# State 2 turned in both halves, and TensorE's order around the table visit, in a selective-scan kernel

### What is the reference?

```python
xz = un @ W_in[i]
xm, z = (xz[..., :E], xz[..., E:])
xm = silu(causal_conv(xm) + conv_b[i])
dbl = xm @ W_xp[i]
dt = softplus(dbl[..., :R] @ W_dt[i] + b_dt[i])
Bm = dbl[..., R:R + N]
Cm = dbl[..., R + N:]
dA = exp(dt[..., None] * A)
dBx = dt[..., None] * Bm[:, :, None, :] * xm[..., None]
h = dA_t * h + dBx_t          # scan over 4096 tokens
y = sum_n(h * C_t)
out = u + ((y + Dp * xm) * silu(z)) @ W_out[i]
```

### What does the change do?

State 2 (n = 1) goes from MIXED to TURNED: VectorE no longer makes its product for half 0, ScalarE scales 256 columns instead of 128, TensorE turns both halves, and row B of state 2 is no longer loaded in spread form. On TensorE `gate` goes from m = 5 to m = 6, behind the transposes of state 8; `step` goes from m = 6 to m = 7, half 0 behind the first and half 1 behind the second transposes of state 9, and ahead of the gathering; `var` at m = 14 goes ahead of the second transposes and the gathering. On ScalarE `half_decay` of state 10 (n = 9), which stood at m = 8, is issued at m = 6, first behind the visit.

```diff
--- before.py
+++ after.py
@@ -22,10 +22,10 @@
 
 
 
-TURNED = (3, 6, 7, 8, 14, 15)
-
-
-MIXED = (1, 12)
+TURNED = (1, 3, 6, 7, 8, 14, 15)
+
+
+MIXED = (12,)
 
 GROUP = 2
 WRING, HRING, SRING, BRING = 8, 4, 3, 3
@@ -35,13 +35,13 @@
 DECAYS_AHEAD, PRODUCT_AHEAD = 4, 2
 
 PE_AT = dict(dbl=0, turn_rows=1, conv=((1, 0, 0), (1, 0, 1), (2, 0, 2), (2, 0, 3), (3, 1, 0), (3, 1, 1), (4, 1, 2), (4, 1, 3)),
-             gate=5, step=6, turn_x=9, back=10, out=12, centre=12, var=14, first_sums=3,
+             gate=6, step=7, turn_x=9, back=10, out=12, centre=12, var=14, first_sums=3,
              first_rows=1, first_conv=((2, 0, 0), (2, 0, 1), (3, 0, 2), (3, 0, 3), (3, 1, 0), (3, 1, 1), (4, 1, 2), (4, 1, 3)))
 ACT_AT = dict(first_silu=0, first_rows=1, rows=0, turned_rows=1, sums=2, visit=5, leaky=9, turned_x=9, history=12, square=13, spread=13, rstd=14,
               scaled=((0, 6, 0), (0, 6, 1), (1, 6, 2), (1, 6, 3), (1, 7, 0), (2, 7, 1), (3, 7, 2), (3, 7, 3), (3, 8, 0),
                       (4, 8, 1), (10, 12, 0), (10, 12, 1), (10, 12, 2), (10, 12, 3), (11, 14, 0), (11, 14, 1), (11, 14, 2),
                       (12, 14, 3), (12, 15, 0), (12, 15, 1), (13, 15, 2), (13, 15, 3), (14, 1, 0), (14, 1, 1), (14, 1, 2), (14, 1, 3), (15, 3, 0), (15, 3, 1), (15, 3, 2), (15, 3, 3)),
-              visit_scaled=((8, 2), (8, 3)))
+              visit_scaled=((8, 2), (8, 3)), after_visit=9)
 DVE_AT = dict(first_normed=1, step_x=8, gated=11, residual=13, statistics=14, normed=15)
 SP_AT = dict(store_bc=4, load_x=5)
 
@@ -587,8 +587,17 @@
                         for at, h, k in AT["first_conv" if q == 0 else "conv"]:
                             if has2 and m == at and h == 0:
                                 conv(t + 2, h, k)
+                        if has1 and m == AT["step"]:
+                            step(t + 1, 0)
+                        if has3 and m == AT["var"]:
+                            var(t + 3)
                         if turn:
                             turn_back(*nxt, 1)
+                        if has1 and m == AT["gate"]:
+                            gate(t + 1, 0, has2)
+                            gate(t + 1, 1, has2)
+                        if has1 and m == AT["step"]:
+                            step(t + 1, 1)
                         if q and m < 2:
                             gather(t - 1, N - 2 + m)
                         if m == AT["first_sums"]:
@@ -599,12 +608,6 @@
                         for at, h, k in AT["first_conv" if q == 0 else "conv"]:
                             if has2 and m == at and h == 1:
                                 conv(t + 2, h, k)
-                        if has1 and m == AT["gate"]:
-                            gate(t + 1, 0, has2)
-                            gate(t + 1, 1, has2)
-                        if has1 and m == AT["step"]:
-                            step(t + 1, 0)
-                            step(t + 1, 1)
                         if has1 and m == AT["turn_x"]:
                             turn_x(t + 1, 0)
                             turn_x(t + 1, 1)
@@ -615,8 +618,6 @@
                             project(t - 1)
                         if has3 and m == AT["centre"]:
                             centre(t + 3)
-                        if has3 and m == AT["var"]:
-                            var(t + 3)
 
                 for s in range(STAGES):
                     t0, end = T0[s], T0[s] + COUNT[s]
@@ -825,9 +826,11 @@
                     for m in range(N):
                         ahead = (t, m + DECAYS_AHEAD) if m + DECAYS_AHEAD < N else (t + 1, m + DECAYS_AHEAD - N)
                         nxt = (t, m + 1) if m + 1 < N else (t + 1, 0)
+                        if has1 and m == AT["visit"] + 1:
+                            half_decay(t, AT["after_visit"])
                         if ahead[0] < end:
                             decays(*ahead)
-                        if nxt[1] not in TURNED + MIXED and nxt[0] < end:
+                        if nxt[1] not in TURNED + MIXED and nxt[0] < end and not (has1 and nxt[1] == AT["after_visit"]):
                             half_decay(*nxt)
                         if m == 0 and q:
                             keep(t - 1, N // GROUP - 1)
```

### Where does the old version spend its time?

The page is one execution under the profiler, slowest core; times in us unless marked ns, Lnnn a source line. Parts: engine busy times, 40 slices in busy tenths (PEclk is TensorE's granted clock), DMA queues, the critical chain, the costliest instruction groups (busy, mean ns, idle before and its releaser), DMA issues. The chain is left out here.

```text
span 2533.2 us, 36291 instructions; the slowest of 8 cores (2519.1 to 2533.2 us)
## 1 busy us (share of the span) xinstructions
PE 2113.4 (83%) x10745; PEld 1339.9 (53%) x10745; DVE 2193.3 (87%) x2434; ACT 2097.6 (83%) x4126; POOL 1913.4 (76%) x994
## 2 busy tenths in 40 slices
PE   3788888888888888888888888768788876899998
PEld 1455555555555555555555555544555555544432
DVE  4799999999999999999999999974999999377775
ACT  2999999999999999999999999847999986466661
POOL 0699999999999999999999999973999999200000
PEclk9899999999999999999999999988999998999999
DMA  5666667767776677667766776735666664000000
GB/s 159 144 166 157 150 159 170 167 153 162 169 167 152 160 170 167 152 160 169 166 154 158 168 166 153 164 76 116 153 158 167 159 148 108 9 1 0 1 1 17
DMA packets 79841, 335.47 MB, mean 132 GB/s; under 512 B 10632, under 2 KB 12832, under 8 KB 58912
## 3 DMA queue, kind: packets, MB, share of 16 engines
q1 hardware_dynamic: 79648, 333.17, 56.1%
HBM read 290.15 MB, written 42.99 MB: 132 GB/s over the span
## 5 line engine op out<-in xcount | busy, mean ns | idle before, releaser
L1118 POOL TENSOR_TENSOR hc<-work,bc_ring 128x1024 f32<-128x1024 f32 x640 | 1509.1, 2369 | 143.8 <-DVE work L980 140.7
L980 DVE TENSOR_TENSOR_SCAN work<-work,kept,bank 128x512 f32<-128x512 f32 x840 | 1042.9, 1263 | 81.3 <-issue 81.3
L546 PE MATMUL bank<-ident,hc 128*128 128x128 f32 x5120 | 663.1, 278 | 53.6 <-POOL hc L1118 51.2
L546 PEld LDWEIGHTS bank<-ident,hc 128*128 128x128 f32 x5120 | 586.7, 144 | 132.9 <-POOL hc L1118 81.0
L775 ACT ACTIVATE work<-dt_s,A_s 128x512 f32<-128x512 f32 x960 | 651.2, 716 | 1.6 <-POOL hc L1118 1.1
L760 ACT ACTIVATE scaled<-dtx_T,B_T 128x256 f32<-128x256 f32 (+1 forms) x1280 | 529.7, 476 | 0.0
L531 PE MATMUL bank<-ident,scaled 128*128 128x128 f32 x2240 | 331.9, 279 | 180.8 <-DVE work L980 92.8
L1108 POOL TENSOR_TENSOR bp<-dtx,bc_ring 128x512 f32<-128x512 f32 x320 | 409.9, 1281 | 61.5 <-DVEq L1070 48.5
L531 PEld LDWEIGHTS bank<-ident,scaled 128*128 128x128 f32 x2240 | 252.4, 142 | 363.6 <-ACT scaled L760 202.0
L980 DVE TENSOR_TENSOR_SCAN work<-bank,kept,bp 128x512 f32<-128x512 f32 x280 | 354.9, 1267 | 0.0
L459 PE MATMUL bank<-un,w_cv 128*128 128x512 f32 x640 | 309.8, 610 | 0.0
(11 more groups left out here) (194 smaller groups left out, 2178.6 us busy)
## 6 DMA issues: line engine op xcount, KB each, us to landing
bc_ring<-bc_rows_dram SPq DMA_DIRECT2D x158, 1024.0 KB, 7.4
bc_ring<-bc_rows_dram SPq DMA_DIRECT2D x80, 768.0 KB, 6.4
bc_rows_dram<-xp_rows SPq DMA_DIRECT2D x40, 1024.0 KB, 7.5
bc_ring<-bc_rows_dram SPq DMA_DIRECT2D x80, 512.0 KB, 4.8
XS<-in_x_dram SPq DMA_DIRECT2D x32, 256.0 KB, 7.3
work<-in_x_dram SPq DMA_DIRECT2D x2, 2048.0 KB, 19.7
XO<-in_x_dram SPq DMA_DIRECT2D x1, 2048.0 KB, 10.6
bc_ring<-in_x_dram SPq DMA_DIRECT2D x1, 2048.0 KB, 28.6
```

What stands on the lines that cost most here:

```text
L546: last = mm(y_bank[h][:, b * P:(b + 1) * P], hc[:, g % HRING, h, b * P:(b + 1) * P], ident[:, :], is_transpose=True, start=n == 0 and b == ...
L980: dve.tensor_tensor_scan(slot, decay, update, kept[:, k:k + 1] if t % NJ else zero_c, ALU.mult, ALU.add).then_inc(S["scan_done"], 1)
L1118: TT(hc[:, g % HRING, :, :], work[:, g % WRING, :, :], spread_row(t, c_row(n)).rearrange("p (o c) -> p o c", o=1).to_broadcast([P, HALVES, ...
```

### How long did it take before?

| what | value |
| --- | --- |
| time, median of three | 2537.79 us |
| the profiled execution, its time and its span | 2535.01 us, 2533.2 us |
| busy share of the span | PE 83%, DVE 87%, ACT 83%, POOL 76% |
| busy in the stretch 200 to 264 us (64 us) | PE 53.26, DVE 59.56, ACT 59.38, POOL 60.60 us |
| ACT waiting in 200 to 1600 us | 35.6 us for the variance (L426, before L680), 28.0 us for the step (L499, before L716), 24.4 us for DVE (before L785), 4.9 us for z (L448) |
| POOL waiting for DVE in 200 to 1600 us | 87.7 us (before L1118) |
| granted TensorE clock, slowest core | 0.972 of full speed |

### What happened to the run time?

New time over old: 1.0100, so slower.

The changed kernel takes 2564.68 us (median of six runs, 2558.61 to 2792.01) against 2542.75 us for the kernel before (median of six, 2535.85 to 2711.32). The ratio is 1.0100, 95% interval 1.0075 to 1.0125: it is slower by about 1%, where the prediction had it faster by 1.8%. The profiled execution took 2558.61 us with a span of 2556.5 us on core 5, against 2535.01 and 2533.2 us before. Its cores span 2547.1 to 2556.5 us (before 2519.1 to 2533.2), at a granted TensorE clock of 0.94 (before 0.97). In part of the executions of most kernels some cores had a lower granted clock and took longer, so the ratios leave out the executions in which this was worst, and beside them the text gives the lowest span that any core had in all executions of a kernel, called its lowest core: 2519.1 us before, 2546.9 us changed.

The account below looks back on a forecast made before the run. The prediction had ScalarE bind sooner than VectorE, at 48.7 us a chunk, and took a period of 49.1 us: 1.2 us less in 39 chunks is 47 us, so 2491 us, between 2468 and 2522 us.

Parts of the forecast that it names:

- the four new transposes: On TensorE, for state 2 fully turned: added work that the prediction said TensorE has room for, with no time charged.
- ScalarE's waiting: In the chunk loop: about 1.2 us a chunk in the table visit and 0.3 us for the variance.
- The removed gaps: VectorE's idle time around the table visit, before the scans of states 8 and 9: up to 2.2 us a chunk saved.
- the step sizes: VectorE waits for them because softplus comes 0.5 to 1 us later: 1.2 us a chunk taken back.
- The product of state 2: VectorE's product, 674 ns listed, is removed: some 0.6 us a chunk saved net of overlap.
- ScalarE's limit: ScalarE's chunk time: 46.8 us busy, plus 0.4, about 1.2 of visit waiting and 0.3 for the variance, 48.7 us.
- sum for VectorE: VectorE's saving in the chunk loop: 2.2 + 0.6 - 1.2 = 1.6 us a chunk.
- floor for GpSimd: The least time a chunk can take on GpSimd, put at 47.9 us.
- The rival: Transposes before z and step wait for PSUM banks, the visit grows, ScalarE loses 0.7 us a chunk: 2565 us; slower 0.09.
- The early decay of state 10: The decay in PSUM issued earlier on ScalarE: said to cost nothing, since its bank should be free by then.

### Why was the prediction wrong?

It forecast 2491 us, faster by 1.8%; the kernel took 2564.68 us and is slower by 1.0%. The steps that failed are two: the four new transposes on TensorE were counted as free, and ScalarE's waiting was put at 1.5 us a chunk where it is 3.8 us. Single parts of the change are compared below by the lowest span that any core had in all executions of a kernel, called its lowest core.

The main cause of the measured outcome is on TensorE at the start of a chunk. State 2, fully turned, puts four transposes ahead of the `dbl` matmuls (the projection of xm whose rows hold the step, B and C), and they wait until VectorE has ended the last scan of the chunk before. The early variance took away the work that stood just before them, so TensorE idles 2.1 us there in each chunk (27 waits, 57.7 us in 1400 us). In the chunk that was looked at the granted clock is then 0.54, the four matmul records of `dbl` take 3.37 instead of 1.91 us, and over the stretch ScalarE, which was as full as VectorE, waits 38.2 us to copy their rows, in 23 waits. With `dbl` moved ahead of those transposes and nothing else changed, the lowest core went from 2546.9 to 2510.3 us. With only the variance back at its old place it went to 2516.0 us. Both halves are needed: state 2 turned alone gave 2521.1 us, against 2519.1 us for the kernel before. In steps of the lowest core the whole is: 2519.1 us before; 2494.3 us with state 2 turned, the early variance and the early decay, and `dbl` ahead of the transposes; 2510.3 us with z and the step at their new places too; 2546.9 us with `dbl` behind the transposes, which is the changed kernel.

**The removed gaps.** The prediction counted 2.2 us a chunk of VectorE's idle time as going. The gaps ahead of the scans of states 8 and 9 went: idle time before those scans with no releaser fell from 61.7 to 14.6 us. But VectorE got other waits for it, 22.2 us for the step sizes (0.8 us a chunk, where 1.2 was put), 22.3 us for PSUM decays, 17.9 us for decays in SBUF and 10.7 us for `back` (D times x plus the sum over the states). The first two go with the new places of z and step: with these at their old places the traces have neither. With the 14.6 and 3.3 us for transposes that is 91 us in 27.4 chunks, 3.3 us a chunk, more than the 2.5 us before. The gap was closed where it was seen, and the scans still had to wait for ScalarE.

**The product of state 2.** The step was 0.6 us a chunk, 24 us, and the mechanism is right where TensorE's order lets it through: under the new orders, state 2 turned with `dbl` first took the lowest core from 2542.2 to 2510.3 us, though this 32 us holds whatever else the turning did. In the old orders it gave nothing that the lowest core shows (2521.1 against 2519.1 us): VectorE's idle time with no releaser before its main scans rose from 61.7 to 75.8 us, and the stretch held 446 read-outs against 445.

**ScalarE's limit.** The prediction put it at 46.8 us busy, plus 0.4, plus 1.2 of waiting in the table visit, plus 0.3 for the variance, 48.7 us, and said that this binds sooner than VectorE. Its own sum for VectorE gives the same, 50.3 less 1.6 is 48.7 us, and the period of 49.1 us that it took holds 0.4 us more, for which it gives no reason. Its floor for GpSimd, 47.9 us, adds up two groups of overlapping instructions; GpSimd's busy time as a whole was 47.2 us a chunk, and nothing in the sum hangs on it. ScalarE's busy time came out at 1295.2 us in 27.4 chunks, 47.2 us, as put. The waits were mis-sized: z and step took 63.2 us in the stretch, 2.3 us a chunk and not 1.2, and the wait for `dbl`, 1.4 us, was in no term. 47.2 and 3.8 us of idle time are the 51.0 us of the measured period. The variance's 35.6 us of waiting went, all of it where 0.3 us a chunk was kept; in its place came 38.2 us for `dbl`.

**What the sum left out.** The prediction treated TensorE as having room, 53 of 64 us busy, and gave the four new transposes no position. Their place in TensorE's list was what mattered, and so was the clock, which the prediction did not speak of. Neither can be seen in a share of busy time.

**The rival.** The strongest way to a slower end was said to be that transposes put before z and step wait for VectorE and stretch ScalarE's table visit, 2565 us. The time is met, by luck, since the mechanism is not the one that made it: the visit did grow from 10.7 to 11.9 us, but with z and step at their old places and all else of the change kept the lowest core stayed at 2546.4 us. Only with the gap ahead of `dbl` gone did those places show their price, 16 us. The transposes that cost most were those of state 2, ahead of `dbl`, at the other end of the chunk.

**What stays open.** The new orders alone, with state 2 left mixed, cost 22 us on the lowest core (2542.2 against 2520.5 us) with `dbl` at 600 ns, which is more than the 16 us of z and step in the other comparison. ScalarE there waits 73.6 us for z and the step, where it was 32.9; the remainder was not taken apart. Why z and step cost nothing while the gap ahead of `dbl` stands is only argued: ScalarE is late once in the chunk either way, and the two losses overlap. The early decay of state 10, which the prediction counted as free, was never run alone. The product of state 2 and the early variance were not measured apart in the 2494.3 us.

### What carries over to other kernels?

When work is added to an engine with room, ask what stands behind it in that engine's list and what it waits for: a transpose that waits for the last scan of a chunk delays everything after it, and the cheap cure is to let the work that is ready go first. Before moving work away from a stretch in which TensorE is already sparse, look at the granted clock of the work that follows; here a wait of 1.47 us left the next four matmul records at 1.91 us, and one of 2.23 us, with less work before it, was followed by 3.37 us. When a change bundles several orders, time each part with the others: here new places for z and step that cost 16 us, and a missing swap of two neighbours worth 37 us, hid a 1% gain.

### What did the runs show of the hardware?

The clock fell not in the idle stretch but over the work behind it: with TensorE busy 0.59 of 2.8 us the granted clock was still 1.00, over the four transposes that ended the wait as well, and in the 3.3 us behind them it was 0.54. The whole-kernel mean hides it: 0.94 against 0.97, yet the two short groups behind the waits ran at 867 instead of 600 ns and at 901 instead of 661 ns, while the convolution's matmuls kept 599 ns.

VectorE's idle time moved rather than went. In the fastest kernel of this study (z and step at their old places and `dbl` first, ratio 0.9899) it waits 55.8 us in the same stretch with no releaser, in 52 waits, nearly the 61.7 us in 50 waits of the kernel before. The changed kernel has only 14.6 us of them and is the slower one.
